# First loads on one queue in order of use, one weight sum moved ahead of the x block sums, and ten matmuls on a tile of ones, in a linear layer with low-rank adapters

**Profile.** One profiled execution on the slowest core, in us unless ns is written; L12 is line 12 of the kernel. 1 busy time (PEld: TensorE's weight loads), 2 busy tenths in 40 slices (PEclk: granted clock), 3 DMA queues, 4 the chain that ended last, 5 costly groups with the idle time before them and its releaser, 6 DMA issues.

```text
span 746.1 us, 14010 instructions
## 1 busy us (share of the span) xinstructions
PE 721.7 (97%) x4216; PEld 644.3 (86%) x4216; DVE 570.9 (77%) x1141; ACT 168.0 (23%) x345; POOL 157.1 (21%) x110
## 2 busy tenths in 40 slices
PE   0999899999999999999999999999999999999997
PEld 0989898889988889988888888889888888888886
DVE  4997898777788777788777788777788777778852
ACT  3433132211222221222221222221222221122210
POOL 3400132211222212122212122212122221122210
PEclk9999999999999999999999999999999999999999
DMA  9866667655766555767555767655667655666431
GB/s 197 173 182 191 199 183 212 200 165 150 188 191 197 174 163 146 200 174 199 183 165 151 188 172 199 188 166 158 171 175 201 195 163 163 157 182 198 141 127 57
DMA packets 123940, 130.32 MB, mean 175 GB/s; under 512 B 13329, under 2 KB 107538, under 8 KB 123922
## 3 DMA queue, kind: packets, MB, share of 16 engines
q1 hardware_dynamic: 123346, 129.57, 62.5%
q10 hardware_dynamic: 576, 0.52, 0.3%
HBM read 79.70 MB, written 50.33 MB: 174 GB/s over the span
## 4 chain that ended last, share of the span: by engine, by line
PE 93%; DVE 3%; DMA 1%; SPq 1%; issue 1%; ACT 1%; POOL 0%; DVEq 0%; ACTq 0%
PE prod L583 30%; PE right L583 24%; PE main L583 20%; PE edge L583 18%; DMA w_raw<-in_L_cond_base_weight 1%; PE prod L588 1%; DVE x_turned L784 1%; SPq L253 0%; DVE s L808 0%; DVE t L908 0%; DVE w_turned L869 0%; DVE t L879 0%; DVE b_turned L834 0%; DVE t L903 0%; ACT xh L467 0%
## 5 line engine op out<-in xcount | busy, mean ns | idle before, releaser
L583 PE MATMUL right<-wh,xh 128*128 128x512 f32 (+1 forms) x512 | 199.2, 394 | 17.2 <-DVE t L879 17.2
L583 PE MATMUL prod<-t,s 128*128 128x512 f32 x696 | 162.6, 389 | 0.0
L448 POOL TENSOR_TENSOR s<-xl,s 128x1024 fp32r<-128x1024 f32 x29 | 70.8, 2442 | 400.7 <-PE right L583 389.7
L583 PEld LDWEIGHTS prod<-t,s 128*128 128x128 f32 x696 | 130.6, 188 | 27.3 <-DVE res L1010 0.2
L583 PE MATMUL main<-wh,xh 128*128 128x288 f32 (+1 forms) x512 | 144.5, 296 | 0.0
L583 PE MATMUL edge<-wh,xh 128*128 128x288 f32 (+1 forms) x512 | 144.3, 295 | 0.0
L583 PEld LDWEIGHTS right<-wh,xh 128*128 128x128 f32 x512 | 96.9, 189 | 18.3 <-DVE t L879 17.4
L583 PEld LDWEIGHTS edge<-wh,xh 128*128 128x128 f32 x512 | 94.3, 188 | 20.4
L439 POOL TENSOR_TENSOR s<-xh 128x1024 fp32r<-128x1024 f32 x29 | 71.0, 2450 | 147.4 <-PE prod L583 94.0
L583 PEld LDWEIGHTS main<-wh,xh 128*128 128x128 f32 x512 | 94.2, 190 | 0.0
L487 ACT COPY h_low<-edge 128x32 f32<-128x32 f32 x64 | 11.9, 186 | 341.3 <-PE edge L583 341.3
(11 more groups left out here) (91 smaller groups left out, 1036.9 us busy)
## 6 DMA issues: line engine op xcount, KB each, us to landing
x_raw<-in_x SPq DMA_DIRECT2D x256, 128.0 KB, 3.3
out<-res SPq DMA_DIRECT2D x64, 512.0 KB, 3.0
b_moving<-b_bounce SPq DMA_DIRECT2D x192, 128.0 KB, 3.1
b_bounce<-b_split SPq DMA_DIRECT2D x64, 256.0 KB, 2.3
a_raw<-in_L_cond_lora_A_w SPq DMA_DIRECT2D x128, 64.0 KB
b_raw<-in_L_cond_lora_B_w SPq DMA_DIRECT2D x128, 64.0 KB, 1.8
w_raw<-in_L_cond_base_weight SPq DMA_DIRECT2D x12, 256.0 KB, 10.8
w_raw<-in_L_cond_base_weight ACTq DMA_DIRECT2D x4, 128.0 KB, 5.0
```

The costliest lines, as they stand in the source:

```text
L448: nc.gpsimd.tensor_tensor(s4[:, :, :], xl[:, 0].bitcast(F32), s2[:, :, :].bitcast(F32), ALU.subtract).then_inc(s4_ready, 1)
L583: return nc.tensor.matmul(bank, stationary, moving, start=first, stop=last, skip_group_check=True)
```

**Starting point.**

| | before |
|---|---|
| median of three runs | 747.05 us (746.97 to 747.62) |
| the profiled execution, its time and its span | 747.87 us, 746.1 us |
| TensorE matmul busy | 721.7 us (97%) |
| VectorE busy | 570.9 us (77%) |
| ScalarE, GpSimd busy | 168.0 us, 157.1 us |
| chain that ended last | TensorE 93%, VectorE 3%, every other entry at most 1% |
| TensorE's idle time, matmuls of `right` | 17.2 us in two waits, the longest 16.8 us, both for VectorE's `t` (L879) |
| TensorE's idle time, turning h | 2.3 us in one wait, for VectorE's `h_split` (L855) |

**Computes.**

```python
def _L0_cond_ref(x, adapter_ids, base_weight, base_bias, lora_A_w, lora_B_w):
    result = jnp.einsum('bsd,od->bso', x, base_weight) + base_bias
    A = lora_A_w[adapter_ids]
    Bw = lora_B_w[adapter_ids]
    h = jnp.einsum('bsd,brd->bsr', x, A)
    lora_out = jnp.einsum('bsr,bor->bso', h, Bw)
    return (result + lora_out).astype(x.dtype)
x = x + _L0_cond_ref(x, itok_B_6_15, weight, bias, lora_A, lora_B)
```

**Change tried.** SyncE's queue now carries all first loads: x tile 0, weight panels 0 and 1, x tile 1, then the ids and the bias, panels 2 and 3 one at a time, and the other panels in twos. Panel 0 came from ScalarE's queue before. GpSimd adds the identity to panels 0 and 1 before it works on the ids, and the bias split moves later on ScalarE and VectorE. `third_table(0)` and `third_table(1)` run ahead of `split_h(2, 0)`, and `sums(3, 1)` behind it. VectorE first fills `s1` with ones; TensorE multiplies that tile by itself ten times, into a bank that is later started afresh, as soon as the first weight panel is turned.

```diff
--- before.py
+++ after.py
@@ -19,6 +19,7 @@
 TINY = 2.0 ** -12
 PLAIN = 3
 WBUFS = 4
+FILLERS = 10
 ALU = mybir.AluOpType
 F32 = mybir.dt.float32
 F32R = mybir.dt.float32r
@@ -161,6 +162,7 @@
         zeroed = sem("zeroed")
         ones_set = sem("ones_set")
         warm_zeroed = sem("warm_zeroed")
+        s1_filled = sem("s1_filled")
         ident_ready = sem("ident_ready")
         own_ready = sem("own_ready")
         own_spread = sem("own_spread")
@@ -301,11 +303,14 @@
                 sp.dma_start(out_rows[bass.ds(2 * P * p + P * t, P), :], res[:, b, t, :]).then_inc(stored[t][b], 16)
 
             load_x(0, 0, True)
+            load_w_panel(sp, PANEL_ORDER[0])
+            load_w_panel(sp, PANEL_ORDER[1])
+            load_x(0, 1, True)
             sp.dma_start(ids_in[:, :], ids.rearrange("(a n) -> a n", a=1)).then_inc(ids_landed, 16)
             sp.dma_start(bias_in[:, :], bias.rearrange("(p k) -> p k", p=P)).then_inc(bias_landed, 16)
-            load_w_panel(sp, PANEL_ORDER[1])
-            load_x(0, 1, True)
-            for g in range(1, NW // 2):
+            for n in range(2, WBUFS):
+                load_w_panel(sp, PANEL_ORDER[n])
+            for g in range(2, NW // 2):
                 load_w(sp, GROUP_ORDER[g])
             sp.wait_ge(ids_step, 4)
             load_adapters(0, 0, True)
@@ -403,6 +408,21 @@
                                     base=-R, pattern=[[0, S]], channel_multiplier=1).then_inc(own_ready, 1)
             pool.wait_ge(own_ready, 2)
 
+            def add_identity(n):
+
+                i = PANEL_ORDER[n]
+                q, c = P * i // DQ, P * i % DQ
+                for k in range(XB):
+                    diagonal = w_raw[Q * q:Q * q + Q, i, k, c + Q * k:c + Q * k + Q]
+                    nc.gpsimd.tensor_tensor(diagonal, diagonal, ident32[Q * q:Q * q + Q, :],
+                                            ALU.add).then_inc(w_plus_i, 1)
+
+            def add_panel(n):
+                pool.wait_ge(w_landed[PANEL_ORDER[n]], 16 * NQ)
+                add_identity(n)
+
+            add_panel(0)
+            add_panel(1)
             pool.wait_ge(ids_landed, 16)
             nc.gpsimd.tensor_copy(ids_f[:, :], ids_in[:, :]).then_inc(ids_step, 1)
             pool.wait_ge(ids_step, 1)
@@ -413,19 +433,9 @@
             nc.gpsimd.tensor_scalar(ids_ok[:, :], ids_f[:, :], 0.0, float(NADAPT - 1), ALU.max, ALU.min).then_inc(ids_step, 1)
             pool.wait_ge(ids_step, 4)
 
-            def add_identity(n):
-
-                i = PANEL_ORDER[n]
-                q, c = P * i // DQ, P * i % DQ
-                for k in range(XB):
-                    diagonal = w_raw[Q * q:Q * q + Q, i, k, c + Q * k:c + Q * k + Q]
-                    nc.gpsimd.tensor_tensor(diagonal, diagonal, ident32[Q * q:Q * q + Q, :],
-                                            ALU.add).then_inc(w_plus_i, 1)
-
-            for n in range(2):
-                pool.wait_ge(w_landed[PANEL_ORDER[n]], 16 * NQ)
-                add_identity(n)
-            for g in range(1, NW // 2):
+            add_panel(2)
+            add_panel(3)
+            for g in range(2, NW // 2):
                 pool.wait_ge(w_landed[2 * GROUP_ORDER[g]], 16 * NQ)
                 for n in (2 * g, 2 * g + 1):
                     pool.wait_ge(w_plus_i, XB * n)
@@ -506,18 +516,17 @@
                 nc.scalar.copy(res[:, b, 1, g.edge_cols[1]], edge[1][:, g.edge_at[1]])
                 nc.scalar.copy(res[:, b, 1, RIGHT], right_bank(p, 1)[:, :]).then_inc(second_ready, 1)
 
-            load_w_panel(act, PANEL_ORDER[0])
             act.wait_ge(warm_zeroed, 1)
             nc.scalar.copy(warm[:, 1:2], warm[:, 0:1])
             act.wait_ge(own_ready, 2)
             for part in (1, 2):
                 nc.scalar.copy(own[Q * part:Q * part + Q, :], own[0:Q, :]).then_inc(own_spread, 1)
-            act.wait_ge(bias_landed, 16)
-            nc.scalar.copy(bias_parts[:, 0, :], bias_in[:, :]).then_inc(bias_split, 1)
             high_x(0, 0, 0, False)
             high_w(0)
             high_w(1)
             high_x(0, 0, 1, False)
+            act.wait_ge(bias_landed, 16)
+            nc.scalar.copy(bias_parts[:, 0, :], bias_in[:, :]).then_inc(bias_split, 1)
             for n in range(2, 6):
                 high_w(n)
             high_a(0, 0, True)
@@ -699,6 +708,10 @@
                     turn_h(0, 1, prod[1][0:3 * Q, P:2 * P])
                 lora(0, t)
 
+            pe.wait_ge(s1_filled, 1)
+            pe.wait_ge(w_is_turned, 1)
+            for _ in range(FILLERS):
+                multiply(prod[0][:, :], s1[:, 0, :], s1[:, 0:HALF // P, :], first=True, last=True)
             pe.wait_ge(w_ready, 2)
             pe.wait_ge(xl_ready, 1)
             right_group(0, 0)
@@ -908,19 +921,20 @@
                 nc.vector.tensor_tensor(t4[:, chunks[c], Q:Q + HALF], wh[:, chunks[c], left_half].bitcast(F32),
                                         t2[:, chunks[c]].bitcast(F32), ALU.subtract).then_inc(t4_ready, 1)
 
+            nc.vector.memset(s1[:, :, :].bitcast(F32), 1.0).then_inc(s1_filled, 1)
             turn_x(0, 0, True)
             turn_w(0)
             low_x(0, 0, 0, True)
             turn_w(1)
             low_w(0)
             low_w(1)
-            dve.wait_ge(bias_split, 1)
-            nc.vector.tensor_tensor(bias_parts[:, 1, :], bias_in[:, :], bias_parts[:, 0, :].bitcast(F32),
-                                    ALU.subtract).then_inc(bias_split, 1)
             turn_x(0, 1, True)
             turn_w(2)
             low_x(0, 0, 1, True)
             turn_w(3)
+            dve.wait_ge(bias_split, 1)
+            nc.vector.tensor_tensor(bias_parts[:, 1, :], bias_in[:, :], bias_parts[:, 0, :].bitcast(F32),
+                                    ALU.subtract).then_inc(bias_split, 1)
             low_w(2)
             low_w(3)
             turn_w(4)
@@ -981,12 +995,12 @@
             fourth_table(1)
             turn_x(3, 0)
             turn_x(3, 1)
+            third_table(0)
+            third_table(1)
+            split_h(2, 0)
             sums(3, 1, False)
-            third_table(0)
-            split_h(2, 0)
-            third_table(1)
+            keep_own(2, 0, prod[0][0:3 * Q, 0:P])
             split_h(2, 1)
-            keep_own(2, 0, prod[0][0:3 * Q, 0:P])
             turn_b(3, 0)
             turn_b(3, 1)
             keep_own(2, 1, prod[1][0:3 * Q, 0:P])
```

**Outcome.** The kernel needs nearly the same time, 0.41% less.

The changed kernel takes 744.32 us (median of six runs, 744.16 to 745.46) where the kernel before takes 747.57 us beside it (746.97 to 748.18). The ratio is 0.9959, with an interval of 0.9948 to 0.9969: 2.3 to 3.9 us of 747.57 us are gained.

What follows compares the result with a forecast made beforehand. TensorE was taken to bound the kernel, waiting only before pair 3. Gains of 1.6 + 0.2 + 1.1 + 0.5 = 3.4 us gave 743.7 us, range 741.2 to 745.9 us, with chance 0.83 for faster.

Steps and rivals of the forecast that it cites:

- ten matmuls: Start-up: they fill time in which TensorE was idle; most of what they save is waited for again, so 0.2 us.
- earlier h: Pair 2: t3 first takes the wait for xh and both sums off h's path; h ready about 1.1 us earlier.
- start-up term: Before the main products: panel 0's sum first, so the wait that ended at 24.62 us ends near 23 us; 1.6 us.
- The collision: Pair 2: GpSimd's s3 hits t3's second half, t3 costs about 6.7 us, TensorE still waits about 1.2 us.
- if the collision misses t3, the time is near 741.5 us: Pair 2: GpSimd's s3 does not slow t3, TensorE's wait for h vanishes, and the time is near 741.5 us.
- clock term: Behind pair 2's shorter wait: the granted clock, 0.77 from 86 to 90 us, drops less; 0.5 us.
- strongest way to no gain: Loads: four more issues on one queue bring adapters late, VectorE waits, TensorE loses what it won; 746.5 us.

**Why the prediction was right.**

The prediction was 743.7 us, 3.4 us under the 747.05 us it started from, as the sum of four terms: 1.6 us from the start-up, 0.2 us from the ten matmuls, 1.1 us from an earlier h (the rank-16 product of x and an adapter) in pair 2, and 0.5 us from a clock that drops less. The kernel took 744.32 us against 747.57 us, a gain of 3.25 us. Of the 0.6 us by which 743.7 us was too low, 0.5 us lies in the figure it started from: beside the changed kernel the kernel before took 747.57 us and not 747.05 us.

**The main cause** is that VectorE hands TensorE its operands earlier in two places, each worth about half. With the start-up changes alone, TensorE reached the `main` products of pair 3, where the steady loop begins, 1.64 us earlier; with the new order in pair 2 alone, 2.02 us earlier; with both, 3.51 us earlier (103.94 to 100.43 us). These are single profiled runs. The medians fell by 1.4 us, 1.2 us and 3.25 us, so each half is worth something by itself, and whether the halves add in full is not shown.

**The start-up term was right in size (1.73 us at the first `main` product, which is the next group of matmuls behind the first products; 1.6 us was given), and its reason was wrong in part.** The prediction had panel 0's sum ahead of the ids bring the first real matmul about 2 us earlier. It came 1.34 us earlier (16.85 to 15.51 us), since panel 1's sum then waited for its own transfer until 9.89 us. The prediction also held panels 2 and 3 to their bytes, as if they still arrived together at 17.78 us. But loaded singly, panel 2 could be turned at 16.96 us instead of 18.71 us, and the whole chain behind it moved by that. With the two panels loaded as one again and all else as changed, the first real matmul stayed at 15.49 us, panel 2 was turned at 18.51 us, and 1.40 of the 1.73 us were lost. The early first matmul by itself was worth at most the other 0.33 us, and two runs of one start-up differ by 0.26 us at that place. It was not tried whether the single loads alone would do; the trace before says they could have brought that turn only 0.68 us forward, since VectorE was busy until 18.03 us. What now holds panel 2 is no longer its transfer: GpSimd works on the ids until 15.95 us and starts panel 2's sum at 16.04 us without a wait. Panel 2's sum ahead of the ids was not tried; VectorE's wait there is 0.35 us.

**The ten matmuls, for which 0.2 us was given, gave nothing that can be seen.** Without them the `main` products start at 28.89 us, with them at 28.90 us; the medians are 744.74 and 744.32 us, with intervals that overlap. In the profiled run the ten did not even bring the fast pace: after them TensorE idled 0.94 us, and 18 real matmuls of 256 columns followed each other every 0.21 us, the pace of the 1.2 GHz level, until 19.5 us; without the ten, the pace of 0.12 us came at 18.6 us. In the run with the start-up changes alone, which has the ten too, the real matmuls were fast from the first, and the `main` products started at 28.81 us all the same. The second weight half was ready at 22.82 us in the changed kernel, and TensorE came to it at 23.1 us, so an earlier end of the first half would mostly have been a longer wait.

**The collision was right.** The prediction said that GpSimd's s3 (a block sum of x) would fall on the second half of t3 (a block sum of the weight, made by VectorE ahead of h), that t3 would cost about 6.7 us, and that a wait of about 1.2 us would stay. It cost 6.66 us, 2.25 us for the first half and 4.49 us for the second, and the wait was 1.02 us, so that 1.3 us came from here and not 1.1. With GpSimd held back until VectorE's sums were done, t3 took 4.45 us and this wait vanished.

**The branch "if the collision misses t3, the time is near 741.5 us" was wrong.** With GpSimd held back in that way the kernel took 744.44 us: the collision moved to a copy for the next h, 0.18 us long without it and 2.18 us with it, and TensorE waited 0.96 us there. VectorE works almost without a pause from t3 to the first res sum of pair 3 (a product added into the output tile), so that a delay of 2 us taken out of one operation came back in another, and that sum began at 97.76 us instead of 97.78 us.

**The clock term was too small for the profiled pair, and is not there in every run.** It was given 0.5 us. In the two profiles it was 1.29 us (the gain rises from 2.87 us at the turn of h to 4.16 us at the first product of pair 3, where the granted clock from 84 to 92 us was 0.79 before and 1.00 after). But of 36 runs of the kernel before, 16 had a mean granted clock of at most 0.997 and a median span of 746.4 us, and 12 had at least 0.999 and 745.7 us. 16 runs of 36 at 0.7 us are about 0.3 us on average, an estimate. That the wait of 2.32 us brings the drop is borne out by the other runs: where it stayed, with the start-up changes alone, 8 of 11 runs had at most 0.997; with the new order alone, where it fell to 1.02 us, none of 11.

**What was missed: two small waits.** The prediction took TensorE to wait for nothing from pair 3 on. With TensorE 4.16 us ahead, VectorE's first res sum, done at about 98.4 us, came too late by 0.43 us, and the gain at the next `main` products was 3.51 us, 0.65 us less. In pair 1 a wait of 0.15 us for the high part of x had taken the 1.73 us down to 1.57 us.

**That the sum fits so well is partly luck.** For the profiled pair it is 1.73 - 0.16 + 1.30 + 1.29 - 0.65 = 3.51 us: the clock gave 0.8 us more than its term, and the two waits that stood at nothing took 0.8 us back.

**The strongest way to no gain did not happen.** The prediction feared that four more issues on the one queue would bring the adapters late. There are eight more (four for panel 0, four because panels 2 and 3 go singly), yet VectorE turned the first adapters at 28.29 us, against 29.82 us before, with no wait in front of them.

**What to carry to other kernels.**

When a start-up chain runs on one busy engine, look for the load whose first half is used earlier than its second: loading it by itself, with its own semaphore, can be worth more than an earlier first matmul; in this kernel the one was worth 1.40 us and the other at most 0.33 us. Warm-up matmuls are worth something only if the real work behind them isn't waiting for operands anyway; compare the end of the slow stretch with the instant at which the next operands are ready. Moving work that collides with another engine can move the collision too: here the engine had almost no idle time to take it in, and 2 us saved in one operation came back in another. A profile is one run: compare it with the spread of the others before its microseconds are added up.

**What the runs showed of the hardware.**

- A VectorE operation can be held up by a GpSimd operation far beyond its own size: two halves of t3, a block sum over 128 x 2048 elements each, took 6.66 us beside GpSimd's s3 and 4.45 us without it, and a copy of 32 elements per partition took 2.18 us instead of 0.18 us. The Trainium skill says, in GPSIMD Engine Reference, key points, that the two engines share their SBUF interfaces and that there is contention "with DVE instructions in a 2-port perf mode or with two SBUF inputs". The trace agrees for t3, which has two inputs in SBUF; which case the copy falls under, no run here shows.
- The records of the granted clock do not show the slow start. The column reads 1.00 from 10 to 19 us of the changed kernel, while the matmuls follow each other every 0.213 us, and 256 columns in 0.213 us is 1.2 GHz; later the same matmuls come every 0.12 us.
- How many real matmuls run at the slow pace differs between runs of the same start-up: 18 in the changed kernel, 17 with s3 held back, none with the start-up changes alone. The Trainium skill says in TensorE: Matmul & The Clock Gate, part 1, What's actually happening, that this count is run-variable; the three runs agree.
- A wait of 2.32 us was followed by a mean granted clock of 0.79 over 8 us in the profiled run of the kernel before; the waits of 1.02 us in the changed kernel and 0.96 us in the run with s3 held back were followed by no drop (matmul pace unchanged at 0.12 us). The drop does not come in every run: a mean granted clock of at most 0.997 was in 24 of the 47 runs of the two kernels that keep the wait of 2.32 us, and in 1 of the 26 runs of the four kernels whose longest wait behind the first real matmul is about 1 us.
